# Two middle feed-forward segments written out, and the last tile's norm chain moved to later places

**Profile.** How to read it: one execution, slowest core, us unless ns; L and a number is a source line. 1 busy time by engine, 2 the same in 40 slices (tenths; PEclk the granted TensorE clock), 3 DMA queues, 4 the chain that set the end, 5 groups by cost and what they waited for, 6 DMA issues and landing times.

```text
span 411.5 us, 7863 instructions
## 1 busy us (share of the span) xinstructions
PE 372.2 (90%) x2554; PEld 174.6 (42%) x2554; DVE 341.1 (83%) x750; ACT 328.3 (80%) x397; POOL 132.6 (32%) x164
## 2 busy tenths in 40 slices
PE   3997999998999998999998999889889979999970
PEld 2763332322332232333232333323257857786750
DVE  5898988889988889988889988999767887869442
ACT  2368899999999999999999999989847646565550
POOL 4168223323710243610125500211132334536220
PEclk9997899999999999999999999999969999999995
DMA  5067396993620112320111210000000000000000
GB/s 160 29 167 202 104 282 189 263 281 118 183 60 0 38 48 67 89 64 0 38 38 46 69 38 2 0 2 2 2 2 2 0 0 2 25 0 25 2 25 25
DMA packets 18964, 27.67 MB, mean 67 GB/s; under 512 B 4436, under 2 KB 10196, under 8 KB 18932
## 3 DMA queue, kind: packets, MB, share of 16 engines
q0 software_dynamic: 7472, 15.48, 13.7%
q1 hardware_dynamic: 11468, 11.88, 9.9%
HBM read 20.00 MB, written 7.34 MB: 66 GB/s over the span
## 4 chain that ended last, share of the span: by engine, by line
PE 43%; issue 21%; ACT 21%; POOL 6%; DVE 5%; DMA 1%; ACTq 1%; SPq 0%; POOLq 0%
ACT p_sb L631 20%; PE ps L1095 18%; PE ps L1074 14%; PE ps L1175 6%; PE ps L979 3%; POOL g0l L560 2%; POOL rstd L472 2%; PE ps L1114 1%; DMA x_sb<-in_x 1%; POOL attn L532 1%; POOL attn L534 1%; DVE xn L709 1%; PE ps L1000 1%; PE ps L991 1%; DVE stat L695 1%
## 5 line engine op out<-in xcount | busy, mean ns | idle before, releaser
L631 ACT ACTIVATE p_sb<-ps 128x1024 f32<-128x1024 f32 x272 | 252.8, 1117 | 9.9 <-PE ps L1074 9.8
L1095 PE MATMUL ps<-p_sb,v_quad 128*9 128x512 f32 (+3 forms) x1280 | 145.2, 536 | 0.0
L802 DVE TENSOR_SCALAR p_sb<-p_sb 128x1024 f32<-128x1024 f32 x192 | 127.7, 694 | 13.7 <-ACT p_sb L631 12.8
L1074 PE MATMUL ps<-q_st,k_st 48*128 48x512 f32 (+3 forms) x640 | 114.5, 427 | 10.8 <-ACT p_sb L631 7.4
L1074 PEld LDWEIGHTS ps<-q_st,k_st 48*128 48x128 f32 x640 | 52.9, 185 | 113.4 <-ACT p_sb L631 102.5
L486 POOL DMA_DIRECT2D k_st<-k_parts x64 | 41.0, 653 | 42.4 <-PE ps L1074 34.7
L811 DVE SCALAR_TENSOR_TENSOR p_sb<-p_sb,msk 128x512 f32<-128x512 f32 (+1 forms) x80 | 46.6, 582 | 7.5 <-ACT p_sb L631 7.3
L472 POOL TENSOR_TENSOR rstd<-var_eps,neg_half 128x4 f32<-128x4 f32 x14 | 18.1, 1292 | 97.3 <-DVE var_eps L704 97.1
L683 ACT ACTIVATE gf<-ps,sc_sb 128x512 f32<-128x512 f32 x32 | 22.1, 690 | 32.5 <-PE ps L1175 32.3
L478 POOL DMA_DIRECT2D q_st<-q_parts x32 | 23.5, 767 | 58.6 <-PE ps L1074 44.0
L1095 PEld LDWEIGHTS ps<-p_sb,v_quad 128*9 128x9 f32 x1280 | 20.9, 89 | 46.7 <-issue 34.0
(11 more groups left out here) (112 smaller groups left out, 376.3 us busy)
## 6 DMA issues: line engine op xcount, KB each, us to landing
k_st<-k_parts POOLq DMA_DIRECT2D x64, 96.0 KB, 2.7
q_st<-q_parts POOLq DMA_DIRECT2D x32, 192.0 KB, 3.6
q_parts<-part SPq DMA_DIRECT2D x32, 64.0 KB
k_parts<-part SPq DMA_DIRECT2D x32, 64.0 KB
w_hi<-in_h POOLq DMA_DIRECT2D x1, 2048.0 KB, 14.2
w_all<-in_h SPq DMA_DIRECT2D x1, 2048.0 KB, 18.4
x_sb<-in_x SPq DMA_DIRECT2D x4, 256.0 KB, 4.0
q_parts<-part SPq DMA_DIRECT2D x32, 32.0 KB
```

Of the source, the lines that this page charges most:

```text
L631: act.activation(p_sb[:, s % PBUF, 2 * half:2 * half + 2, :], ps[:, slot:slot + 2, :], ACT.Exp, scale=SCALE).then_inc(exp_done, 1)
L802: i = dve.tensor_scalar(p, p, LO, HI, ALU.max, ALU.min)
L1074: i = pe.matmul(ps[:, 2 * slot + bank, first:first + TILE - c0], k_st[rows, kb // NB, key:key + 128], q_st[rows, t, hp * TILE + c0:(hp + 1 ...
L1095: i = pe.matmul(ps[32 * head:32 * head + VW, B_ACC + t % 2, c0:], v_quad[:, kb, head, :], p_sb[:, s % PBUF, 2 * unit + bank, first:first + ...
```

**Timings so far.**

| what | value |
|---|---|
| time, median of 3 runs | 416.0 us (413.62 to 416.06) |
| time of the profiled execution | 413.62 us |
| its span | 411.5 us |
| PE busy | 372.2 us, 90% |
| DVE busy | 341.1 us, 83% |
| ACT busy | 328.3 us, 80% |
| POOL busy | 132.6 us, 32% |
| feed-forward segments begin at | 300.27 us of the span |

**Task.**

```python
x = x + layernorm(attention(layernorm(x)))
n = layernorm(x)
h = silu(n @ w1.T * s1) * (n @ w2.T * s2)      # 128 -> 512: gate and up
h = gelu(h @ h1.T * sh1)                       # 512 -> 512
h = gelu(h @ h2.T * sh2)                       # 512 -> 512
x = x + layernorm(h @ w3.T * s3)               # 512 -> 128: down
```

**Patch.** The loop over segments 1 and 2 becomes a Python loop, so both are written out with constant counters, on every engine. With that the tables can place work in segment 1, and tile 3's chain is placed anew. On DVE the statistics of the projected attention go from the second up product to the second h2 product of segment 0, the residual (make_x1) from the first h2 to the third, its statistics from the third up to the fourth h2, the norm from the second h2 of segment 0 to the first h1 of segment 1, and the low half of the turned input from down of segment 0 to the second up of segment 1. PE's turn and ACT's copy of it go from down of segment 0 to the last h1 of segment 1. POOL takes both of tile 3's inverse roots behind the last up of segment 0.

```diff
-            with eng.Fori(1, NT - 1) as t:
+            for t in range(1, NT - 1):
                 segment(t, "mid", "mid")
...
 # POOL
-            between = {(-1, 3): [(root, ("ffn", 2))], (0, 1): [(root, ("att", 3))], (0, 2): [(root, ("ffn", 3))]}
+            between = {(-1, 3): [(root, ("ffn", 2))], (0, 3): [(root, ("att", 3)), (root, ("ffn", 3))]}
...
 # ACT
-                (0, "h1", 2): [(copy_attnT, NT - 1, B_MID)], (0, "h2", 0): [(ffn_input_hi, 2)], (0, "down", 0): [(ffn_input_hi, 3)]}
+                (0, "h1", 2): [(copy_attnT, NT - 1, B_MID)], (0, "h2", 0): [(ffn_input_hi, 2)], (1, "h1", 3): [(ffn_input_hi, 3)]}
...
 # DVE
-                (0, "h1", 1): [(norm_ffn, 2)], (0, "up", 1): [(stats_att, 3)], (0, "h2", 0): [(ffn_input, 2), (make_x1, 3)],
-                (0, "up", 2): [(stats_ffn, 3)], (0, "h2", 1): [(norm_ffn, 3)], (0, "down", 0): [(ffn_input, 3)]}
+                (0, "h1", 1): [(norm_ffn, 2)], (0, "h2", 0): [(ffn_input, 2)], (0, "h2", 1): [(stats_att, 3)], (0, "h2", 2): [(make_x1, 3)],
+                (0, "h2", 3): [(stats_ffn, 3)], (1, "h1", 1): [(norm_ffn, 3)], (1, "up", 1): [(ffn_input, 3)]}
...
 # PE
-                (0, "h2", 0): [(turn_x1, 2, (xTl_ready, 2))], (0, "down", 0): [(turn_x1, 3, (xTl_ready, 3))]}
+                (0, "h2", 0): [(turn_x1, 2, (xTl_ready, 2))], (1, "h1", 3): [(turn_x1, 3, (xTl_ready, 3))]}
```

**Outcome.** The edit saved 0.56% of the run time.

| what | before | after |
|---|---|---|
| median of 20 runs each | 415.59 us | 413.08 us |
| time of the profiled execution | 413.62 us | 411.65 us |
| its span | 411.5 us | 409.8 us |
| time less span, range over the runs | 2.07 to 2.16 us | 1.74 to 1.85 us |

The ratio of the runs is 0.9944, with a 95% interval of 0.9924 to 0.9964: the kernel is about 2.3 us faster (1.5 to 3.2). One run of each kernel took far longer (670.81 and 825.72 us) and is not in the ratio. The range of time less span of the kernel before comes from 29 later runs of it.

A forecast was written before the change was run, and what follows sets the result against it. The prediction took TensorE as the limit in the feed-forward stretch, counting only waits that reach it. Its terms, -2.8 +1.0 +1.0 -0.4 = -1.2 us, gave 414.8 us, between 412.0 and 417.3.

The forecast's parts named there:

- The wait that goes: Segment 0, last quarter of the gated value: TensorE's 2.82 us wait for GpSimd disappears, put at -2.8 us.
- The residual in down's way: Segment 0, before the last h2 low half: inverse root and residual hold VectorE 2.5 us, TensorE spares 1.5; loss 1.0 us.
- The norm and the low half in segment 1: Segment 1, on VectorE ahead of the gated value, where TensorE has no slack: loss of 1.0 us for the two.
- The turn: Turn of tile 3's input on TensorE, from segment 0 to segment 1: it only moves, no size put.
- The writing out: Loop over segments 1 and 2 written out: removes register work, no loop boundary showing as TensorE gap; gain perhaps 0.4 us.
- The strongest way to a slower kernel: Norm and low half delay segment 1's gated value fully, residual blocks down longer: 418 us; slower by over 1% 0.07.

**Why the prediction was right in direction and too small in size.**

The prediction was 414.8 us, 1.2 us below the kernel before, in a range of 412.0 to 417.3. Measured were 413.08 us, by the ratio 2.3 us below, inside the range. The main cause of the gain is that the statistics and the residual of tile 3's norm chain no longer run on VectorE ahead of segment 0's last gating products: the 2.82 us for which TensorE waited for GpSimd there are gone, and the stretch around it fell from 17.36 to 14.32 us. Its parts, one by one:

- **The wait that goes, put at 2.8 us.** The mechanism held, the size was off. With the residual also out of down's way the stretch is 13.17 us, 4.19 less than before; 0.35 of that is the turn, which moved, so some 3.8 us went. The sum counted only the one long wait and left out the small ones that the same chain made: products that start 0.23 us apart when nothing holds them stood 0.45 us apart at 328.13 us of the span, behind a gate product that followed the residual, and up to 0.30 and 0.34 us apart in down, where low halves of h2 came late behind the norm. With the loop written out and the chain left where it was, the wait stayed at 2.85 us, so the new places remove it and not the constant counters.
- **The residual in down's way, put at 1.0 us.** The wait was 0.83 us, and moving the residual alone behind the last h2 low half shortened the stretch by 1.15 us. The size held in the sum although its two parts were off: VectorE lost 0.90 us of waiting and 1.13 us of residual there, 2.0 and not 2.5, as a low half ran during the inverse root, and TensorE had about 1.2 us to spare and not 1.5.
- **The norm and the low half in segment 1, put at 1.0 us.** This term was mis-sized. Taking both out of the way shortened that segment's stretch by 1.85 us, from 23.61 to 21.76, and TensorE's wait from 1.42 to 0.25 us. The 1.0 us was put for the two together, without a split. By GpSimd's timeline the norm cost about 0.5 us, half of its own 1.11, and the low half of the turned input about 1.3, twice its own 0.68: it pushed an h2 low half of VectorE into a GpSimd subtraction, where it took 1.40 us instead of 0.68. That collision is what the sum left out.
- **The turn, put at nothing.** It left segment 0, where it took 0.35 us, and cost nothing visible in segment 1: with norm and low half out of the way there the stretch was 21.76 us with the turn, and 21.72 in a kernel without it. So moving it was worth about 0.3 us.
- **The writing out, put at 0.4 us.** Alone it was worth about 0.7 us: 0.27 and 0.10 us in the two segments, and 0.3 us outside the profiled span, which no row of the trace could show (time less span is 2.07 to 2.16 us with the loop, 1.74 to 1.85 without). By timing alone, a ratio of 0.9971 with an interval of 0.9939 to 1.0003, this share isn't secured.

The sum by the traces is -4.19 with the turn in it, +1.15 for down, +1.85 and 0.04 for the work and the turn in segment 1, -0.27 and -0.17 in the written-out segments and the end, and -0.33 outside the span: -1.9 us. The timed runs say -2.3, with an interval from -3.2 to -1.5. Whether the rest is noise or has a cause is open. One candidate is the clock: after the same wait of 2.8 us TensorE kept its full clock in the trace of the kernel before and lost it in that of the kernel with only the loop written out, which cost about 1.35 us. The granted clock averaged over a whole run fits this: of the twelve runs of the latter kernel the four at 0.968, the traced one among them, took 415.8 to 418.0 us, the five at 0.972 took 412.7 to 413.7, and the other three, at 0.974 to 0.976, 412.5 to 415.8; it was 0.970 or lower in 10 of 29 runs of the kernel before and in 3 of 19 of the changed one. These averages don't show at which place the clock was lost.

That the total came this near is partly luck. By the traces the gains came out about 1.6 us larger than put (1.0 at the wait and its gaps, 0.3 each for the turn and the writing out), and the give-backs 1.0 us larger; the two errors offset each other.

The strongest way to a slower kernel, that the moved work blocks down and the gated value by more than was gained, happened in part, with 3.0 us of give-back against 3.8 us of gain. Where the loop was kept and the chain still went late, the balance tipped: TensorE waited 3.44 us at the turn and the kernel took 417.53 us.

**What to carry to other kernels.**

Look at what each new place stands ahead of. A piece of work taken from ahead of one critical value came to stand ahead of the next two (an activation half that down needs, a gated value of the next segment), and gave back some 3 of about 4 us; moved once more, into time in which VectorE idled or behind the value in question, the two spots gave 1.15 and 1.85 us back in their stretches, each in a kernel of its own; both moves together weren't run. A delay can also grow on its way: a piece of 0.68 us cost about 1.3, because it pushed its neighbour into another engine's work. And when a long wait is to go, count also the small gaps around it that have the same cause.

**What the runs showed of the hardware.**

- **Two waits of nearly the same length left TensorE at different clocks.** After a wait of 2.85 us, in the trace of the kernel with only the loop written out, the granted clock averaged 0.57 over the next ten products, after one of 2.82 us in that of the kernel before it was 1.00, and after one of 3.44 us, with the chain late and the loop kept, it averaged 0.62 over the next 13; after the waits of 0.83 and 1.42 us of the changed kernel it stayed at 1.00. At the lower level (1.2 GHz) products of 512 columns start 0.43 us apart, at full speed (2.4 GHz) 0.23. The Trainium skill's page "TensorE: Matmul & The Clock Gate", section "What's actually happening", says that "the default state is throttled, and activity releases the throttle"; these traces agree, as under products without gaps the granted clock was 0.51 from 337.67 to 341.18 us behind the wait of 2.85 us, and 1.00 from there on.
- **A loop of two rounds had a price outside the span.** Time less span was 2.07 to 2.16 us in the runs of the two kernels with the loop and 1.74 to 1.85 in those of the four without, also where the loop was the only difference.
- **VectorE's subtraction slowed under GpSimd's subtraction, and not under its inverse root.** A 128x512 subtraction with two SBUF inputs took 1.40 us when it began while GpSimd subtracted, and 0.68 us apart from it; two in a row across GpSimd's inverse root (128x4, 1.38 us) took 1.29 us together, and 1.28 where GpSimd was idle.
